# First pass of a graph network: rows picked by two 4-byte products in place of six 2-byte ones, in batches of seven columns, with TensorE's program written out

## The chip, the cores and the metric

The kernel runs on one core of a Trainium2 chip. The metric is device time in microseconds (us) of that core. Three runs of the kernel before gave 4341.06, 4348.09 and 4354.21 us, with a median of 4348.09.

A core has five engines with programs of their own: TensorE (PE) multiplies matrices, VectorE (DVE), ScalarE (ACT) and GpSimd (POOL) compute elementwise, SyncE (SP) starts DMA transfers. POOL here mostly starts indirect DMAs, which gather rows of a DRAM table by an index. Engines meet only by semaphores.

## The reference

Four graph layers follow one another, each as `x = x + layer(relu(layernorm(x)))`, on a graph of 3125 nodes with 128 features and 100000 edges. The change is in the pass over the edges for the first layer:

```python
w = sigmoid(edge_wt)
deg = segment_sum(concat(w, ones), concat(dst, nodes))
dinv = deg ** -0.5
norm = dinv[row_a] * w_a * dinv[col_a]
xw = x @ W_sn
out = segment_sum(norm[:, None] * xw[row_a], col_a) + bias
```

So each edge takes the row of its source node from a table of node rows, scales it by the edge's weight, and adds it to the row of its target node. The second layer does the like with 32 relations; the kernel runs it as a second pass over the same sorted edges.

## The kernel before, in words

The edges are sorted by cell: a cell is a pair of a target tile of 128 nodes and a source window of 256 nodes. Each cell is padded so that a *column* of 128 edges (one on each partition) lies within one cell. There are T = 1120 columns.

`chunk_tables` prepares the passes. Its SP queue writes small tables to DRAM (lines 603 to 609), its TensorE makes the node rows `xw`, DVE scales them by `dinv` into the tile `nodes` (line 728), and then splits `nodes` into three 2-byte parts whose sum is the 4-byte value: a memset and five operations over 3200 elements a partition (lines 732 to 737). The block ends when all of its engines have.

`pass_zero` is the pass that the change is about. Before, it takes the columns in 140 batches of 8. Of a batch, the rows of 4 columns are *picked* on TensorE and those of 4 are *fetched* by indirect DMA (line 847, POOL, one DMA a column, from the table `nodes0` in DRAM). The engines do this for batch b:

- SP loads the source numbers of the picked columns, spread over all partitions (`srcs`, line 815).
- DVE compares them with the partition's number in two halves (`oh_src`, line 883, `one_hot_sources`). That gives 2-byte one-hot matrices: source node by edge. It then makes for every column the matrix edge by target node, with the edge's weight in it (`od`, line 889, `weighted_targets`), once TensorE has scattered batch b-2 (`summed`). Behind that come two or three small steps of another task, the relation weights of the second layer (lines 897 to 904).
- TensorE *gathers* (line 957): for each picked column, two halves of the window by three parts are six products of 128x128 into `r_ps`. The row of the table at which a product starts is a number held in a register, so an instruction that computes an address (named ISA or FUSED_REGOPS in the rows) stands ahead of each product.
- ACT copies `r_ps` to `rows` (line 863).
- TensorE *scatters* (line 964): one product for each column, `od` by row, into `sums`. Both operands are 4 bytes wide. The trace records such a product as two weight loads and two matmuls.
- POOL may start the fetches of batch n once TensorE has summed batch n-4 (`summed` and `NB` = 4).

TensorE's order is: gather batch b+1, scatter the picked columns of b, load the plan of b+2, wait for the fetched rows of b (`landed`), scatter the fetched columns of b. The *plan* is 12 numbers, loaded to registers from SBUF by one TENSOR_LOAD (line 945). Its program is a loop with a body of 20 batches, run 6 times, and that body once more behind it (line 993). POOL's program is written out; ACT, DVE and SP loop over 4 batches.

Of the kernel before, what the change touches and what calls it, by code (L numbers as in the profile page):

```python
# [4 lines left out]
F32 = mybir.dt.float32  # L5
# [7 lines left out]
P = 128  # L13
# [34 lines left out]
RING = 4 * G  # L48
PASS1_LEAD = 25
# [43 lines left out]
def program(nc, A, out):  # L93
    with ExitStack() as ctx:
# [19 lines left out]
        M["wrel"] = sb("wrel", [P, T // (4 * G) - 1, F], F32)  # L114
# [26 lines left out]
        with ExitStack() as passes:  # L141
            M["sorted"] = sb("sorted", [P, T, NR], F32, passes)
            M["nodes"] = sb("nodes", [P, NT, F], F32, passes)
            M["dinv"] = sb("dinv", [P, NT], F32, passes)
            M["index"] = sb("index", [P, DENSE], I32, passes)
            with ExitStack() as split:
                M["parts"] = sb("parts", [P, 3, 2 * NW, F], BF16, split)
                chunk_tables(nc, A, M, D, sem)
                pass_zero(nc, A, M, D, sem)
            relation_tables(nc, M, D, sem)  # L150
            pass_one(nc, A, M, D, sem)
# [408 lines left out]
def chunk_tables(nc, A, M, D, sem):  # L560

    with ExitStack() as ctx:
# [78 lines left out]
        def _(v):  # L641
# [95 lines left out]
            link(nc.vector.tensor_copy(parts[:, 2, 0:NT, :], rest))  # L737

# [34 lines left out]
def pass_zero(nc, A, M, D, sem):  # L773

    with ExitStack() as ctx:
# [3 lines left out]
        QUAD = G // 2  # L779
        STEPS = 2 * NB  # L780
        BATCHES = T // G
        SPAN = 20
        assert T % (SPAN * G) == 0
        LOOPS = T // (NB * G)
        LEAD = 3
        plan = sb("plan", [1, BATCHES + 1, QUAD + G], I32)
        stage = sb("stage", [P, NB, G, NR], F32)
# [4 lines left out]
        fetched = sb("fetched", [P, NB, QUAD, F], F32)  # L792
# [6 lines left out]
        parts = M["parts"][:, :, :, :].rearrange("p k t f -> p (k t f)")  # L799
# [13 lines left out]
        def _(sp):  # L813
            def load(i, b):
                sp.dma_start(srcs[:, b, :], D["src_rows"][bass.ds(i * (NB * G) + b * G, QUAD), :].rearrange("c e -> (c e)")
                             .partition_broadcast(P)).then_inc(src_in[b], 16)
# [4 lines left out]
            by_batch = lambda k: D["tables"][k:k + 1, 0:T].rearrange("o (a r) -> o a r", r=G)  # L821
            sp.dma_start(plan[:, 0:BATCHES, 0:QUAD], by_batch(TILE)[:, :, 0:QUAD]).then_inc(tables_in, 16)
            sp.dma_start(plan[:, 1:BATCHES + 1, QUAD:QUAD + G], by_batch(COLUMN)).then_inc(tables_in, 16)
# [12 lines left out]
        @block.gpsimd  # L836
        def _(pool):
            nc.gpsimd.iota(iota_i[:, :], [[P, 2]], base=0, channel_multiplier=1).then_inc(iota_done, 1)
            pool.wait_ge(index_ready, 1)
            pool.wait_ge(nodes_out, 16)  # L840
            for n in range(BATCHES):
                if n >= NB:
                    pool.wait_ge(summed, n - NB + 1 + LEAD)
                pool.sem_inc(M["seen"], 1)
                for k in range(QUAD):
                    at = n * G + QUAD + k
                    nc.gpsimd.indirect_dma_start(fetched[:, n % NB, k, :], None, D["nodes0"][:, :],  # L847
                                                 bass.IndirectOffsetOnAxis(ap=index[:, at:at + 1], axis=0)
                                                 ).then_inc(landed[n % NB], 16)
            for b in range(NB):  # L850
                pool.wait_ge(landed[b], 16 * QUAD * (BATCHES // NB))

        @block.scalar
        def _(act):
            def stage_batch(i, b):
                nc.scalar.activation(stage[:, b % NB, :, :], M["sorted"][:, bass.ds(i * (NB * G) + b * G, G), :],
# [19 lines left out]
        def _(v):  # L876
# [10 lines left out]
            def weighted_targets(b):  # L887
                for k in range(G):
# [52 lines left out]
        def _(pe):  # L941
            def plan_of(slot, first, last):
# [3 lines left out]
                    flat[0:1, bass.ds(slot * (QUAD + G) + first, last - first)], engines=[mybir.EngineType.PE],  # L946
# [3 lines left out]
            def gather(i, b, tiles):  # L950
                pe.wait_ge(src_ready, i * SPAN + (b + 1))
                if not (isinstance(i, int) and i == 0 and b == 0):
                    pe.wait_ge(rows_out, i * SPAN + b)
# [13 lines left out]
            def body(i, last):  # L967
                now = plan_of(i * SPAN + 1, 0, QUAD + G)
                for b in range(SPAN):
                    tiles, cols = now[0:QUAD], now[QUAD:QUAD + G]  # L970
                    if not (last and b == SPAN - 1):
                        gather(i, b + 1, tiles)
                    pe.wait_ge(rows_out, i * SPAN + (b + 1))
                    pe.wait_ge(dst_ready, i * SPAN + (b + 1))
                    for k in range(QUAD):
                        scatter(b, k, cols[k])
                    if b + 2 < SPAN or b + 1 < SPAN and not last:
                        now = plan_of(i * SPAN + (b + 2), 0, QUAD + G)
                    elif b + 1 < SPAN:
                        now = [None] * QUAD + list(plan_of(i * SPAN + (b + 2), QUAD, QUAD + G))  # L980
                    pe.wait_ge(landed[b % NB], i * (16 * QUAD * SPAN // NB) + (16 * QUAD * (b // NB + 1)))
                    for k in range(QUAD, G):
                        ins = scatter(b, k, cols[k])
                    ins.then_inc(summed, 1)

# [894 lines left out]
```

## Time and profile before

| what | us |
|---|---|
| median of 3 runs | 4348.09 |
| profiled execution | 4355.1 |
| its span | 4353.4 |
| first pass, from the first instruction of its block to DVE's first use of the sums | 1240.6 to 2041.4 |
| TensorE busy over the span | 3216.1 (74%) |
| DVE busy | 3049.6 (70%) |
| POOL busy | 2542.6 (58%) |
| ACT busy | 1215.1 (28%) |

One execution was profiled. In the rows, PE is TensorE's matmuls and PEld its weight loads; PEldq and SPq are instructions of a queue itself (register and branch instructions, DMA issues), which count as no busy time. Times are from the start of the span. "x24" is a count of instructions. Matmuls overlap one another, so that the pace of products is read from the starts of groups and not from the duration of one. The idle time stands in brackets or behind the bar, with what ended it; "issue" is a wait for nothing that the profile shows. The first pass takes about 800 us of the span. A lower number in it is worth its full size, since the next block starts only when all engines have left this one.

### The profile page before, as it was taken

Reading aid. Unit: us, or ns where it says so; the run is one execution under the profiler, and the core shown is the slowest. Engines: PE = TensorE matmul, PEld = TensorE weight load, DVE = VectorE, ACT = ScalarE, POOL = GpSimd, SP = SyncE. Lnnn points to the kernel's source line nnn. Section 1 sums busy time; section 2 is a strip of 40 time slices with the busy share of each in tenths; the row PEclk is TensorE's granted clock in tenths of the full one; section 3 lists DMA queues with packets and bytes.
Section 4 is the critical chain, followed back from the end, with each engine's and each line's share of the span. In section 5 each row is a group of like instructions: output and inputs, shape, how many; then the busy total and the mean of one; then the engine's idle time right before and its main releaser. Section 6 shows DMA issues by size and latency. Waiting matters only on the chain. (4 is left out here: it accounts for less than half of the span.)

```text
span 4353.4 us, 81263 instructions
## 1 busy us (share of the span) xinstructions
PE 3216.1 (74%) x22050; PEld 2502.4 (57%) x22054; DVE 3049.6 (70%) x10649; ACT 1215.1 (28%) x2458; POOL 2542.6 (58%) x2323
## 2 busy tenths in 40 slices
PE   3554544445268888897977889899999698968785
PEld 2222222222147777775436667777777598958775
DVE  9988888888455555566436677888888522289996
ACT  0000000000001111111320123455677300268888
POOL 1577777777446777774017777777775000038876
PEclk9756555555589999999989899999999799989998
DMA  2000000000162333333552234456666377744432
GB/s 81 3 3 3 3 3 3 3 3 3 45 68 70 71 70 71 71 73 48 244 247 69 76 103 127 137 162 172 177 192 183 111 253 241 232 153 146 160 118 68
DMA packets 469405, 442.68 MB, mean 102 GB/s; under 512 B 161584, under 2 KB 425864, under 8 KB 465027
## 3 DMA queue, kind: packets, MB, share of 16 engines
q1 hardware_dynamic: 401027, 347.27, 26.5%
q0 software_dynamic: 68096, 91.43, 9.6%
q8 instruction: 204, 3.34, 0.3%
q14 instruction: 78, 0.64, 0.1%
HBM read 268.13 MB, written 170.34 MB: 101 GB/s over the span
## 5 line engine op out<-in xcount | busy, mean ns | idle before, releaser
L1153 POOL DMA_INDIRECT p_rows<-nodes,index x784 | 814.9, 1039 | 512.3 <-DMA p_releases<-releases 238.1
L395 POOL DMA_INDIRECT records<-stage,pos x784 | 783.1, 999 | 359.5 <-issue 237.8
L1250 PE MATMUL p_banks<-p_one_src,p_weighted_dst 128*128 128x256 f32 x2240 | 734.6, 422 | 0.0
L503 PE MATMUL rank_ps<-oh_cell,rest 128*128 128x328 bf16 x784 | 353.5, 452 | 499.9 <-DVE lin L438 498.5
L847 POOL DMA_INDIRECT p_fetched<-nodes,p_index x560 | 560.8, 1001 | 228.8 <-issue 186.7
L889 DVE TENSOR_SCALAR p_one_dst<-iota_f,p_stage 128x128 f32<-128x128 f32 x1120 | 300.7, 359 | 294.4 <-PE p_sums L964 294.4
L1855 POOL TENSOR_TENSOR hT<-hT,gat_cnt 128x1024 f32<-128x1024 f32 (+2 forms) x88 | 185.8, 2126 | 543.2 <-DVE hT L1750 543.1
L503 PEld LDWEIGHTS rank_ps<-oh_cell,rest 128*128 128x128 bf16 x784 | 104.6, 133 | 640.1 <-issue 571.0
L1177 DVE TENSOR_SCALAR p_one_dst<-iota_f,p_stage 128x128 f32<-128x128 f32 x1120 | 268.9, 284 | 253.7 <-POOLq L1159 98.7
L957 PE MATMUL p_r_ps<-parts,p_oh_src 128*128 x3360 | 409.7, 229 | 38.0 <-issue 19.7
L1255 PEld LDWEIGHTS p_banks<-p_rows,p_weighted_dst 128*128 128x128 f32 x2240 | 342.6, 198 | 128.7 <-issue 102.2
L1255 PE MATMUL p_banks<-p_rows,p_weighted_dst 128*128 x2240 | 363.4, 286 | 60.3 <-issue 59.7
L1247 PE MATMUL p_banks<-p_one_dst,p_one_src 128*128 128x128 bf16 x2240 | 323.2, 225 | 88.8 <-DVE p_weighted_dst L1183 81.4
L957 PEld LDWEIGHTS p_r_ps<-parts,p_oh_src 128*128 128x128 bf16 x3360 | 310.7, 96 | 134.2 <-issue 43.9
L1183 DVE TENSOR_TENSOR p_weighted_dst<-p_one_dst,p_stage 128x512 f32<-128x512 f32 x560 | 383.6, 685 | 0.0
L1123 ACT ACTIVATE p_cell<-p_banks 128x512 f32<-128x512 f32 x325 | 194.0, 597 | 637.3 <-PE p_banks L1250 629.6
L505 PE MATMUL rank_ps<-oh_cell,tri 128*128 128x328 bf16 x784 | 363.8, 465 | 0.0
L1250 PEld LDWEIGHTS p_banks<-p_one_src,p_weighted_dst 128*128 128x128 f32 x2240 | 350.6, 197 | 2.0
L1180 DVE TENSOR_SCALAR p_one_src<-iota_f,p_stage 128x256 f32<-128x256 f32 x1120 | 351.7, 354 | 0.0
L438 DVE CUSTOM_DVE_ANT_0 junk<-oh_cell,rank_ps 128x328 bf16<-128x328 bf16 x784 | 340.2, 486 | 2.9 <-PE rank_ps L505 2.5
L1247 PEld LDWEIGHTS p_banks<-p_one_dst,p_one_src 128*128 128x128 bf16 x2240 | 226.4, 101 | 192.1 <-issue 104.6
L413 DVE TENSOR_SCALAR oh_cell<-iota_cell,stage 128x328 bf16<-128x328 f16 x784 | 196.0, 313 | 157.8 <-ACT stage L375 157.8
(354 smaller groups left out, 5602.5 us busy)
## 6 DMA issues: line engine op xcount, KB each, us to landing
nodes<-rt_y SPq DMA_DIRECT2D x25, 2048.0 KB, 6.3
counts<-p_cell SPq DMA_DIRECT2D x325, 128.0 KB
raw<-p_cell SPq DMA_DIRECT2D x325, 128.0 KB
l_adj<-raw SPq DMA_DIRECT2D x13, 3200.0 KB, 12.3
gcn_cnt<-counts SPq DMA_DIRECT2D x12, 3200.0 KB, 11.9
gat_cnt<-counts SPq DMA_DIRECT2D x25, 1280.0 KB, 5.9
pen<-p_pen SPq DMA_DIRECT2D x325, 64.0 KB
p_srcs<-src_rows SPq DMA_DIRECT2D x140, 128.0 KB, 3.1
```

The costliest lines, as they stand in the source:

```text
L395: nc.gpsimd.indirect_dma_start(D["records"][:, :], bass.IndirectOffsetOnAxis(ap=pos[b][:, k:k + 1], axis=0), stage[:, b, k, 0:NR], None).t ...
L438: last = nc.vector.tensor_tensor_reduce(out=junk[:, k, :], in0=oh[:, q % NG, k, :], in1=acc[k][:, :], scale=1.0, scalar=0.0, op0=ALU.mult, ...
L503: nc.tensor.matmul(acc[k][:, :], M["rest"][0:P, 0:P], oh[:, (q - 1) % NG, k, :], start=False, stop=True, skip_group_check=True)
L505: last = nc.tensor.matmul(acc[k][:, :], M["tri"][0:P, 0:P], oh[:, q % NG, k, :], start=False, stop=True, skip_group_check=True)
L847: nc.gpsimd.indirect_dma_start(fetched[:, n % NB, k, :], None, D["nodes0"][:, :], bass.IndirectOffsetOnAxis(ap=index[:, at:at + 1], axis=0 ...
L957: ins = nc.tensor.matmul(r_ps[:, k, :], oh_src[:, b % 2, half, k * P:k * P + P], parts[:, bass.ds(tiles[k] + (part * 2 * NW + half) * F, F ...
L1153: nc.gpsimd.indirect_dma_start(rows[:, k % RING, :], None, D["nodes1"][:, :], bass.IndirectOffsetOnAxis(ap=M["index"][:, k:k + 1], axis=0) ...
L1180: nc.vector.tensor_scalar(os[:, j, k, :], M["iota_f"][:, :], f(k, S_LOC), None, ALU.is_equal)
L1183: nc.vector.tensor_tensor(weighted[:, j, :, :, :], bcast(od[:, j, :, :].unsqueeze(2), [P, 2, 2, P]), bcast(both.unsqueeze(3), [P, 2, 2, P] ...
L1247: nc.tensor.matmul(banks[:, bass.ds(slots[k] + (SUMS + half * P), P)], short(os[:, j, k, half * P:half * P + P]), short(od[:, j, k, :]), s ...
L1250: nc.tensor.matmul(banks[:, bass.ds(slots[k] + (SUMS + W), W)], weighted[:, j, k, 0, :], os[:, j, k, :], start=False, stop=True, skip_grou ...
L1255: nc.tensor.matmul(banks[:, bass.ds(sums[k], F)], weighted[:, j, k, 1, :], rows_flat[:, bass.ds(at[k] * (F // 64), F)], start=False, stop= ...
```

## The change

- The three parts and their making are gone. The table that is picked from is `nodes` itself, 4 bytes wide, with room for one tile more that is set to zero (`all_nodes`).
- `oh_src` is written 4 bytes wide. A picked column takes two products of 4 bytes in place of six of 2 bytes.
- A batch is 7 columns (`GZ`), 4 picked and 3 fetched. There are 160 batches. Picked columns go from 560 to 640, fetched ones from 560 to 480.
- TensorE's loop is gone: its 160 batches are written out, and the place of the plan in SBUF is a constant.
- `wrel` gets 39 places in place of 34, since DVE's loop makes one relation in each turn and now has 39 turns with such steps.

The order on TensorE, first in the kernel before: from the last picked column of a batch to the gather behind it. ISA rows compute an address, L945 is the plan's load.

```order
L964 MATMUL p_sums<-p_rows,p_one_dst 128x128
L945 ISA
L945 TENSOR_LOAD p_plan
L981 ISA
L964 ISA
L964 MATMUL p_sums<-p_fetched,p_one_dst 128x128
```

The same place in the changed kernel:

```order
L952 MATMUL p_sums<-p_rows,p_one_dst 128x128
L935 TENSOR_LOAD p_plan
L952 ISA
L952 MATMUL p_sums<-p_fetched,p_one_dst 128x128
L952 ISA
```

The load stays at its place; the two address instructions around it have gone, as the place of the plan and the count that is waited for are constants.

On DVE, from the node rows to the first two batches of the first pass, before (L733 to L737 make the parts, L883 is `oh_src`, L889 `od`):

```order
L728 TENSOR_SCALAR nodes<-ct_pps,dinv 128x128 x25
L732 MEMSET parts 128x3x64
L733 CAST parts<-nodes 128x3200
L734 TENSOR_TENSOR hT<-nodes,parts 128x3200
L735 CAST parts<-hT 128x3200
L736 TENSOR_TENSOR hT<-hT,parts 128x3200
L737 CAST parts<-hT 128x3200
L562 UNCONDITIONAL_BRANCH
L875 UNCONDITIONAL_BRANCH
L920 CAST p_index<-sorted 128x1120
```

The same place in the changed kernel:

```order
L726 MEMSET nodes 128x128
L729 TENSOR_SCALAR nodes<-ct_pps,dinv 128x128 x25
L562 UNCONDITIONAL_BRANCH
L865 UNCONDITIONAL_BRANCH
L910 CAST p_index<-sorted 128x1120
L912 CAST p_iota_p<-p_iota_i 128x2
L913 MEMSET p_wcomp 128x312
```

The memset moves ahead of the node rows, and nothing follows them in the block. Within a batch DVE's rows stay in order; `od` has 7 instructions in place of 8.

The diff, cut:

```diff
+GZ, QUAD = 7, 4
...
-        M["wrel"] = sb("wrel", [P, T // (4 * G) - 1, F], F32)
+        M["wrel"] = sb("wrel", [P, T // (4 * GZ) - 1, F], F32)
...
-            M["nodes"] = sb("nodes", [P, NT, F], F32, passes)
+            M["all_nodes"] = sb("nodes", [P, 2 * NW, F], F32, passes)
+            M["nodes"] = M["all_nodes"][:, 0:NT, :]
...
+            nc.vector.memset(M["all_nodes"][:, NT:2 * NW, :], 0.0)
             for t in range(NT):
                 v.wait_ge(pr_done, t + 1)
                 nc.vector.tensor_scalar(M["nodes"][:, t, :], pps[t % 2][:, :], M["dinv"][:, t:t + 1], None,
                                         ALU.mult).then_inc(pr_taken, 1)
-            v.wait_ge(pr_taken, NT)
-            parts, rest = M["parts"], M["hT"][:, :, :]
-            nc.vector.memset(parts[:, :, NT:2 * NW, :], 0.0)
-            link(nc.vector.tensor_copy(parts[:, 0, 0:NT, :], M["nodes"][:, :, :]))
-            link(nc.vector.tensor_tensor(rest, M["nodes"][:, :, :], parts[:, 0, 0:NT, :], ALU.subtract))
-            link(nc.vector.tensor_copy(parts[:, 1, 0:NT, :], rest))
-            link(nc.vector.tensor_tensor(rest, rest, parts[:, 1, 0:NT, :], ALU.subtract))
-            link(nc.vector.tensor_copy(parts[:, 2, 0:NT, :], rest))
...
-        QUAD = G // 2
-        BATCHES = T // G
-        SPAN = 20
+        BATCHES = T // GZ
...
-        oh_src = sb("oh_src", [P, 2, 2, QUAD * P], BF16)
-        od = sb("one_dst", [P, 2, G, P], F32)
+        oh_src = sb("oh_src", [P, 2, 2, QUAD * P], F32)
+        od = sb("one_dst", [P, 2, GZ, P], F32)
...
-                for k in range(QUAD):
-                    at = n * G + QUAD + k
+                for k in range(GZ - QUAD):
+                    at = n * GZ + QUAD + k
                     nc.gpsimd.indirect_dma_start(fetched[:, n % NB, k, :], None, D["nodes0"][:, :],
...
                     for half in range(2):
-                        for part in range(3):
-                            ins = nc.tensor.matmul(r_ps[:, k, :], oh_src[:, b % 2, half, k * P:k * P + P],
-                                                   parts[:, bass.ds(tiles[k] + (part * 2 * NW + half) * F, F)],
-                                                   start=(half + part == 0), stop=(half == 1 and part == 2))
+                        ins = nc.tensor.matmul(r_ps[:, k, :], oh_src[:, b % 2, half, k * P:k * P + P],
+                                               table[:, bass.ds(tiles[k] + half * F, F)], start=(half == 0), stop=(half == 1))
...
-            gather(0, 0, plan_of(0, 0, QUAD))
-            with pe.Fori(0, BATCHES // SPAN - 1) as i:
-                body(i, False)
-            body(BATCHES // SPAN - 1, True)
+            gather(0, plan_of(0, 0, QUAD))
+            now = plan_of(1, 0, QUAD + GZ)
+            for b in range(BATCHES):
+                tiles, cols = now[0:QUAD], now[QUAD:QUAD + GZ]
+                if b + 1 < BATCHES:
+                    gather(b + 1, tiles)
+                pe.wait_ge(rows_out, b + 1)
+                pe.wait_ge(dst_ready, b + 1)
+                for k in range(QUAD):
+                    scatter(b, k, cols[k])
...
+                pe.wait_ge(landed[b % NB], 16 * (GZ - QUAD) * (b // NB + 1))
+                for k in range(QUAD, GZ):
+                    ins = scatter(b, k, cols[k])
+                ins.then_inc(summed, 1)
```

## Rows read from the trace of the kernel before

**Rows 1.** Two stretches: length, busy (count) PE, PEld, DVE, ACT, POOL, PEclk, DMA, GB/s.

```profile
400.00:600.00 200.00, 99.98 (x461) 54.02 (x462) 164.03 (x807) 5.50 (x19) 153.22 (x154) 0.56 0.03 3
1300.00:2000.00 700.00, 632.24 (x4969) 510.14 (x4968) 415.94 (x1523) 92.10 (x248) 498.42 (x496) 0.98 0.35 71
```

**Rows 2.** Timeline, two batches of the first pass: start us, us, engine, line, count [idle].

```profile
1581.72 2.92 PE L957 MATMUL p_r_ps<-parts,p_oh_src 128*128 x24
1581.99 2.14 DVE L889 TENSOR_SCALAR p_one_dst<-iota_f,p_stage 128x128 f32<-128x128 f32 x8 [2.20 <-PE p_sums L964]
...
1584.68 1.15 PE L964 MATMUL p_sums<-p_rows,p_one_dst 128*128 128x128 f32 x8
1584.69 0.63 DVE L883 TENSOR_SCALAR p_oh_src<-p_srcs,p_iota_p 128x512 bf16<-128x512 bf16 x2
...
1585.52 0.95 POOL L847 DMA_INDIRECT p_fetched<-nodes,p_index  x1 [0.30 <-issue]
...
1586.16 1.15 PE L964 MATMUL p_sums<-p_fetched,p_one_dst 128*128 128x128 f32 x8 [0.33 <-issue]
...
1587.15 2.85 PE L957 MATMUL p_r_ps<-parts,p_oh_src 128*128 x24
1587.42 2.14 DVE L889 TENSOR_SCALAR p_one_dst<-iota_f,p_stage 128x128 f32<-128x128 f32 x8 [2.10 <-PE p_sums L964]
...
1591.06 0.62 DVE L883 TENSOR_SCALAR p_oh_src<-p_srcs,p_iota_p 128x512 bf16<-128x512 bf16 x2 [0.24 <-issue]
```

**Rows 3.** Timeline, the last batch of a loop body and the next.

```profile
1596.49 1.06 PE L964 MATMUL p_sums<-p_fetched,p_one_dst 128*128 128x128 f32 x8
...
1602.40 1.87 PE L957 MATMUL p_r_ps<-parts,p_oh_src 128*128 x13 [4.85 <-issue]
```

**Rows 4.** The plan's load by its line (ns min/median/max), and four products at 1570.71.

```profile
L945 PEldq TENSOR_LOAD <-p_plan x141: 522/848/870, 1251.2 to 2037.7; - x141
...
1570.71 0.39 PE L957 MATMUL p_r_ps<-parts,p_oh_src 128*128 x4
```

**Rows 5.** The fetches: groups of both passes, then line L847 alone, ns min/median/max.

```profile
L847 POOL DMA_INDIRECT p_fetched<-nodes,p_index x560 | 560.8, 1001 | 228.8 <-issue 186.7
...
L1153 POOL DMA_INDIRECT p_rows<-nodes,index x784 | 814.9, 1039 | 512.3 <-DMA p_releases<-releases 238.1
...
L847 POOL DMA_INDIRECT p_fetched<-nodes,p_index x559: 948/955/1246, 1250.0 to 2029.4; - x187
...
DMA to landing us min/median/max: 2.4/3.2/6.4
```

**Rows 6.** Groups by shape on DVE: busy us, mean ns | idle.

```profile
L883 DVE TENSOR_SCALAR p_oh_src<-p_srcs,p_iota_p 128x512 bf16<-128x512 bf16 x280 | 88.1, 356 | 20.2 <-DMA p_wcomp<-in_L_gnn_w_comp 12.2 <-issue 8.0
...
L1180 DVE TENSOR_SCALAR p_one_src<-iota_f,p_stage 128x256 f32<-128x256 f32 x1120 | 351.7, 354 | 0.0
...
L324 DVE CAST edge<-w_bf 128x784 f32<-128x784 bf16 x3 | 2.5, 842 | 0.1
```

**Rows 7.** Where the first pass starts and ends: timeline, and SP's last table by its line.

```profile
1218.37 3.22 SPq L609 DMA_DIRECT2D src_rows<-ct_src_t  x1
...
DMA to landing us min/median/max: 16.4/16.4/16.4
...
1227.56 1.76 DVE L733 CAST parts<-nodes 128x3200 bf16<-128x3200 f32 x1
...
1238.27 1.83 DVE L737 CAST parts<-hT 128x3200 bf16<-128x3200 f32 x1
1240.58 0.38 SPq L818 DMA_DIRECT2D nodes<-nodes  x1
...
1248.73 1.01 POOL L847 DMA_INDIRECT p_fetched<-nodes,p_index  x1 [8.00 <-DMA nodes<-nodes]
...
1255.28 3.41 PE L957 MATMUL p_r_ps<-parts,p_oh_src 128*128 x24 [11.35 <-DVE p_oh_src L883]
...
2041.41 3.49 DVE L934 TENSOR_TENSOR hT<-p_sums,nodes 128x3200 f32<-128x3200 f32 x1 [4.52 <-PE p_sums L964]
```

More of the change, by code:

```diff
@@ L142, in program @@
             M["sorted"] = sb("sorted", [P, T, NR], F32, passes)
-            M["nodes"] = sb("nodes", [P, NT, F], F32, passes)
+            M["all_nodes"] = sb("nodes", [P, 2 * NW, F], F32, passes)
+            M["nodes"] = M["all_nodes"][:, 0:NT, :]
             M["dinv"] = sb("dinv", [P, NT], F32, passes)
             M["index"] = sb("index", [P, DENSE], I32, passes)
[L146 to L149, printed above, removed]
+            chunk_tables(nc, A, M, D, sem)
+            pass_zero(nc, A, M, D, sem)
             relation_tables(nc, M, D, sem)
@@ L778, in pass_zero @@
         NB = 4
-        QUAD = G // 2
         STEPS = 2 * NB
-        BATCHES = T // G
-        SPAN = 20
-        assert T % (SPAN * G) == 0
-        LOOPS = T // (NB * G)
+        BATCHES = T // GZ
+        assert T % (NB * GZ) == 0
+        LOOPS = T // (NB * GZ)
         LEAD = 3
-        plan = sb("plan", [1, BATCHES + 1, QUAD + G], I32)
-        stage = sb("stage", [P, NB, G, NR], F32)
+        plan = sb("plan", [1, BATCHES + 1, QUAD + GZ], I32)
+        stage = sb("stage", [P, NB, GZ, NR], F32)
         srcs = sb("srcs", [P, NB, QUAD * P], BF16)
-        oh_src = sb("oh_src", [P, 2, 2, QUAD * P], BF16)
-        od = sb("one_dst", [P, 2, G, P], F32)
+        oh_src = sb("oh_src", [P, 2, 2, QUAD * P], F32)
+        od = sb("one_dst", [P, 2, GZ, P], F32)
         rows = sb("rows", [P, 2, QUAD, F], F32)
-        fetched = sb("fetched", [P, NB, QUAD, F], F32)
+        fetched = sb("fetched", [P, NB, GZ - QUAD, F], F32)
         index = sb("index", [P, T], I32)
@@ L798, in pass_zero @@
         assert (NT - 1) * F == (NW - 1) * 2 * F
-        parts = M["parts"][:, :, :, :].rearrange("p k t f -> p (k t f)")
+        table = M["all_nodes"][:, :, :].rearrange("p t f -> p (t f)")
         xc, sq = M["hT"], M["nodes"]
@@ L850, in _ @@
             for b in range(NB):
-                pool.wait_ge(landed[b], 16 * QUAD * (BATCHES // NB))
+                pool.wait_ge(landed[b], 16 * (GZ - QUAD) * (BATCHES // NB))
         @block.scalar
@@ L855, in stage_batch @@
             def stage_batch(i, b):
-                nc.scalar.activation(stage[:, b % NB, :, :], M["sorted"][:, bass.ds(i * (NB * G) + b * G, G), :],
+                nc.scalar.activation(stage[:, b % NB, :, :], M["sorted"][:, bass.ds(i * (NB * GZ) + b * GZ, GZ), :],
                                      ACT.Copy).then_inc(stage_ready, 1)
@@ L887, in weighted_targets @@
             def weighted_targets(b):
-                for k in range(G):
+                for k in range(GZ):
                     ins = nc.vector.tensor_scalar(od[:, b % 2, k, :], M["iota_f"][:, 0:P], stage[:, b, k, D_LOC:D_LOC + 1],
@@ L945, in plan_of, with gather @@
                 return nc.values_load_multi_w_load_instructions(
-                    flat[0:1, bass.ds(slot * (QUAD + G) + first, last - first)], engines=[mybir.EngineType.PE],
+                    flat[0:1, slot * (QUAD + GZ) + first:slot * (QUAD + GZ) + last], engines=[mybir.EngineType.PE],
                     min_val=0, max_val=(NT - 1) * F, skip_runtime_bounds_check_because=
                     "chunk_tables derives every entry from a count of cells that is between 1 and CELLS")[1]
[L950 to L953, printed above, removed]
+            def gather(b, tiles):
+                pe.wait_ge(src_ready, b + 1)
+                if b:
+                    pe.wait_ge(rows_out, b)
                 for k in range(QUAD):
                     for half in range(2):
-                        for part in range(3):
-                            ins = nc.tensor.matmul(r_ps[:, k, :], oh_src[:, b % 2, half, k * P:k * P + P],
-                                                   parts[:, bass.ds(tiles[k] + (part * 2 * NW + half) * F, F)],
-                                                   start=(half + part == 0), stop=(half == 1 and part == 2))
+                        ins = nc.tensor.matmul(r_ps[:, k, :], oh_src[:, b % 2, half, k * P:k * P + P],
+                                               table[:, bass.ds(tiles[k] + half * F, F)], start=(half == 0), stop=(half == 1))
                 ins.then_inc(gathered, 1)
@@ L965, in scatter @@
                                         skip_group_check=True)
[L967 to L984, printed above, removed]
             pe.sem_inc(gathered, LEAD)
```

10 lines of the change are left out of this document (7 added, 3 removed).

## The prediction

> **What bounds the kernel now.** I read the busy time by stretches first, since the change touches one stage: of the first pass, 1300 to 2000 us keeps TensorE busy for 632 of 700 us, at a granted clock of 0.98 (the upper of its two levels, 2.4 GHz), with DVE at 416 and POOL at 498 [rows 1]. TensorE is the bound by that view, but a busy share doesn't say what sets its pace. The timeline does. A gather starts at 1581.72 and the next at 1587.15: a batch of 8 columns takes 5.43 us. It is 24 short products from 1581.72 to 1584.68 (2.96 us, 0.123 each), then four 4-byte products and a stall until 1586.16 (1.48), then four more until 1587.15 (0.99, or 0.248 each) [rows 2].
>
> Three things in it are not work of the array. First, four of the short products fit in 0.39 us where they are issued in a burst behind queued 4-byte ones [rows 4], so that one needs under 0.10 us. The 0.123 of a whole gather is the pace at which TensorE's queue can compute an address and issue. A 4-byte product is longer than that. Its pace: a group of eight records is 1.15 long and the next group starts 0.99 after it, so the last record reaches 0.16 past that start [rows 2]; a group that follows without a stall is 1.06 long [rows 3]; (1.06 - 0.16)/4 = 0.225 us, and 0.248 with the restart behind a stall. Second, the stall (1.48 - 0.99 = 0.49) is the plan's load: a TENSOR_LOAD takes 0.848 us on the queue [rows 4], and the queue is only a few products ahead when it reaches it. Third, at the end of a loop body TensorE finishes its last batch at 1597.4 and sits idle until 1602.40, 4.85 us [rows 3]; there are 6 such jumps.
>
> POOL is next. A fetch costs 1001 ns, and the idle time before it that waits for no one is 186.7/560 = 0.33 us, together 1.33; four make 5.3 of the 5.43 us of a batch [rows 5]. It hardly waits for TensorE (228.8 - 186.7 = 42 us in all), so it has almost nothing to spare either.
>
> **The change, part by part.** I count from the block's start at 1240.58 to 2041.41, where DVE takes the sums: 800.8 us [rows 7].
>
> *The parts.* The making of them runs on DVE from 1227.56 to 1238.27 + 1.83 = 1240.10, and the next block starts 0.5 us later. It is not all gain. SP waits in the same block for its last table, issued at 1218.37 and landed 16.4 us later, at 1234.8 [rows 7]. With the same 0.5 behind it the block would end at 1235.3. The gain is 5.3 us, not the 12.7 that DVE sheds. The memset of one tile lies ahead of the node rows, under waits for TensorE: nothing.
>
> *TensorE.* A batch becomes 8 + 4 + 3 = 15 products of 4 bytes. At 0.225 the array needs 3.4 us, and at 0.248 3.7. The queue needs 15 x 0.123 + 0.85 = 2.7 us and some waits. So it gets ahead by 0.1 us with each product, 1.2 us over the twelve that stand before the load, and the load is hidden. (In the kernel before nothing could hide it, as the queue itself set the pace.) The six jumps go. Written out code should stream as well as the body of 20 batches did: of the 68 us in which TensorE was idle from 1300 to 2000, five jumps of 4.85 and some 129 plan stalls of 0.33 [rows 2] make 67, so nothing else in it waited for code, and a batch now holds fewer instructions. TensorE alone would then take 160 x 3.4 = 544 to 160 x 3.7 = 592 us.
>
> By the Trainium skill, FP8 and Floating Point Precision, section TensorE Precision Notes, a full 4-byte product is four passes through the array. By count of passes a picked column goes from 6 to 8, and picking gets dearer. The trace agrees on the array (0.225 against two or more short ones) and shows why it need not matter: the six cost 6 x 0.123 = 0.74 us by issue, the two 0.45 to 0.50.
>
> *DVE.* `od` loses one of eight (2.14/8 = 0.27 us). `oh_src` is written 4 bytes wide: 512 elements of 2 bytes cost 356 ns, 256 of 4 bytes cost 354 [rows 6]. The 4-byte rate is at most 1.76/3200 = 0.55 ns an element, from a cast whose sides differ in width [rows 7]; 256 more elements are 0.14 us, twice a batch 0.28. So the two edits cancel. From the start of `od` to the end of `oh_src` a batch takes 1584.69 + 0.63 - 1581.99 = 3.33 us, and one in four, at DVE's loop edge, 1591.06 + 0.62 - 1587.42 = 4.26 [rows 2]: mean 3.56, or 570 us in all. It can run beside TensorE, as `od` is two deep. The other end: the cast from 2 to 4 bytes of 784 elements took 842 ns [rows 6], 1.07 each, though it writes with gaps; at that rate 256 + 256 elements cost 0.43 more each, 0.86 a batch. I take the first, since the contiguous mixed cast is the nearer row.
>
> By the Trainium skill, VectorE: DVE Perf Modes, section What auto-detection actually checks, a one-source operation with both sides in SBUF takes the two-port double rate whatever the widths. That speaks for the first end; no row here has a contiguous 2-byte source and 4-byte result.
>
> *POOL.* 480 fetches in place of 560, three a batch. This is now the longest: 3 x 1.33 = 4.0 us against 3.4 to 3.7 for TensorE and 3.6 for DVE. What is the pace when nobody is waited for? Below: 0.95 + 0.30 = 1.25 to 1.26, as the fetch at 1585.52 [rows 2]. Above: fetches are longer while DVE runs its `od`, up to 1246 ns, and in the second pass, where DVE is denser, their mean is 1039 ns; with 0.33 that is 1.37 [rows 5]. DVE will be busy for 3.6 of 4 us. I take 1.34. The first fetch starts 8.2 us after the block [rows 7], the last 479 x 1.34 = 641.9 later, it lands 3.2 after that [rows 5], three products and the hand to DVE are 1.1: 654.4 us. Against 800.8 that saves 146.4.
>
> *Others.* ACT copies 0.6 and stages 0.25 us of work in 4; SP loads one table a batch; both wait. The 39 turns of relation weights in place of 34 are in DVE's mean.
>
> Sum: 146.4 + 5.3 = 151.7 us. The profiled execution took 4355.1 (span 4353.4), 7 above the median of the runs; it would become 4203.4, and a median run 4348.1 - 151.7 = 4196.4. What follows the pass is unchanged and starts when DVE has the sums.
>
> **Rivals.**
> - *TensorE stays the bound.* The plan's load stays in the open and products keep the restart pace: 8 x 0.248 = 1.98 for the gather, 1.48 with the stall, and 3 x 0.248 = 0.74, together 4.20 us. 14.7 us to the first gather [rows 7] + 672 + 1.1 = 688; saved 113 + 5 = 118: 4230. For it: 0.248 is what most groups show. Against: both parts of it come from the stall.
> - *DVE becomes the bound*, with `oh_src` at one element a cycle: 3.56 - 0.27 + 0.86 = 4.15 us a batch, 664 + 15 + 5 = 684; saved 117 + 5 = 122: 4226. For it the row at 842 ns, against it the cast at 1.76 us.
> - *Fetches keep to their best pace*, 1.26 us: 8.2 + 603.5 + 4.3 = 616; saved 185 + 5 = 190: 4158. For it, half of all fetches take 955 ns or less; against it, DVE would have to stay out of the way.
> - *The clock falls* (the other side). TensorE will now wait for fetches in every batch. In 400 to 600 us it was busy for half of the time and the granted clock was 0.56 [rows 1]; near the lower level (1.2 GHz) a product costs 0.45 us, a batch 6.7, the pass 15 + 1075: 4348 + 289 - 5 = 4632. It turns slower than before from (800.8 + 5.3 - 15)/160 = 4.9 us a batch or 0.33 a product. Against it: busy would be 3.4 of 4.0 us, near the 0.90 at which the clock was 0.98.
>
> **How the numbers follow.** POOL as the bound at 1.30 to 1.37 has 0.57, and these two paces give 4177 and 4211; TensorE 0.14; DVE 0.14; the best pace 0.10; the clock 0.03; 0.02 for what I don't see. The likeliest gives 4196. The range of 4155 to 4240 takes in all but the clock and some of the edges. A change of less than 0.3% (13 us) can't be told from none here: faster 0.96, same 0.01, slower 0.03.
>
> **What would show it.** In the changed profile: the first fetch to the last at 1.34 us apart, with TensorE's scatter of fetched rows idle for a DMA in most batches; the gather's 16 records some 1.8 to 2.0 us; no stall at the plan's load; no gap near 4.85 us; `oh_src` near 0.49 us; the pass's block starting about 5 us earlier. A mean of `oh_src` near 0.78, fetches waiting for TensorE each batch, or a PEclk below 0.9 in the pass would make the prediction wrong.

## The result and the profile after

| | median us | range | runs |
|---|---|---|---|
| before | 4347.47 | 4341.06 to 4354.21 | 6 |
| after | 4323.94 | 4320.72 to 4329.37 | 6 |

The ratio is 0.9944, with a 95% interval of 0.9932 to 0.9956. The change saves 23.5 us, or 0.56%. The forecast was 4196 us, in a range of 4155 to 4240: the sign is right, but less than a sixth of the gain is there.

The pass did get shorter. Its block now starts at 1232.5 (1240.6 before) and DVE takes the sums at 2015.15 (2041.41 before), as the timeline of the changed kernel shows. Columns are start, duration, engine, line.

```profile
1232.48 0.38 SPq L808 DMA_DIRECT2D nodes<-nodes  x1
...
1232.53 1.19 DVE L910 CAST p_index<-sorted 128x1120 int32<-128x1120 f32 x1 [4.92 <-PEq L562]
...
2015.15 3.49 DVE L924 TENSOR_TENSOR hT<-p_sums,nodes 128x3200 f32<-128x3200 f32 x1 [2.96 <-PE p_sums L952]
```

So the pass takes 782.7 us where 800.8 stood and 654.4 was forecast. One stretch of the pass, to lay beside the second of [rows 1] (busy and count of PE, PEld, DVE, ACT, POOL, then PEclk):

```profile
1300.00:2000.00 700.00, 531.94 (x4381) 502.51 (x4381) 486.22 (x1641) 107.24 (x291) 436.27 (x439) 1.00 0.31 69
```

TensorE fell from 632 to 532 of 700 us, at a granted clock of 1.00 (before 0.98), the upper of its two levels. POOL fell from 498 to 436. DVE rose from 416 to 486. No engine is busy for more than 76% of the time, so none is "full", and still the pass is hardly faster. By the forecast POOL was to be the bound, with one fetch after another. The group of its fetches, to lay beside the first row of [rows 5] (busy us, mean ns | idle before, what ended most of it), says that it isn't:

```profile
L837 POOL DMA_INDIRECT p_fetched<-nodes,p_index x480 | 478.6, 997 | 294.2 <-PE p_sums L952 172.7
...
  PE p_sums L952: 172.7, 115
  issue: 113.6, 364
...
DMA to landing us min/median/max: 2.4/2.9/4.7
```

A fetch costs about what was forecast (997 ns and 113.6/364 = 0.31 us of idle time of its own, 1.31 in all, for 1.34), but POOL sat idle for 172.7 us, 115 times, until TensorE had scattered. Before, it waited for TensorE for hardly 42 us in all. So the question is what TensorE does. Two batches of its timeline and the start of a third (idle time in brackets), to lay beside [rows 2]:

```profile
1601.78 0.93 PE L952 MATMUL p_sums<-p_fetched,p_one_dst 128*128 128x128 f32 x6 [1.28 <-issue]
...
1602.55 1.95 PE L946 MATMUL p_r_ps<-nodes,p_oh_src 128*128 x16
...
1603.50 1.01 POOL L837 DMA_INDIRECT p_fetched<-nodes,p_index  x1 [1.26 <-PE p_sums L952]
...
1604.34 1.06 PE L952 MATMUL p_sums<-p_rows,p_one_dst 128*128 128x128 f32 x8
...
1606.57 0.93 PE L952 MATMUL p_sums<-p_fetched,p_one_dst 128*128 128x128 f32 x6 [1.18 <-issue]
...
1607.34 1.95 PE L946 MATMUL p_r_ps<-nodes,p_oh_src 128*128 x16
...
1609.12 1.06 PE L952 MATMUL p_sums<-p_rows,p_one_dst 128*128 128x128 f32 x8
...
1610.02 0.91 PE L952 MATMUL p_sums<-p_fetched,p_one_dst 128*128 128x128 f32 x6
...
1611.87 2.05 PE L946 MATMUL p_r_ps<-nodes,p_oh_src 128*128 x16 [0.94 <-DVE p_oh_src L873]
```

A gather starts at 1602.55 and the next at 1607.34: 4.79 us, where 4.0 was forecast. It is 1.79 for the gather, 0.89 for the scatter of picked rows, then a hole, then 0.77 for the three fetched ones. The hole is between the picked and the fetched columns: 1.34 us by the starts, 1.18 of them idle, in which the array waited for no DMA and no engine ("issue"). That is where TensorE's queue loads the plan. POOL's fetch at 1603.50 waits for `p_sums` for 1.26 us because of the hole at 1601.78. The load itself, to lay beside [rows 4] (min/median/max in ns, then the starts of the first and the last):

```profile
L935 PEldq TENSOR_LOAD <-p_plan x161: 523/2633/2665, 1243.6 to 2011.3; - x161
...
L935 PEldq TENSOR_LOAD <-p_plan x2: 1325/1978/2631, 1603.8 to 1608.5; - x2
```

It takes 2.633 us, where 0.848 stood in [rows 4] and 0.85 in the forecast. Before, the load was of 12 numbers; now it is of 11. A load of fewer numbers takes three times as long. The second row holds two loads that follow one another: one of 2631 ns, which starts at 1603.8 and so ends at 1606.4, just before the fetched columns at 1606.57, and one of 1325 ns. Through the whole pass every fourth load is a short one, and its batch has no hole: at 1610.02 the fetched columns follow at once. A slot of the plan is now 11 numbers, or 44 bytes, so only every fourth slot starts on a multiple of 16 bytes, counted from the plan's start; before, at 48 bytes, every slot did. The minimum of 523 is the first load, of 4 numbers from slot 0.

The good batches bring little, as TensorE then waits for DVE's `oh_src`: the row at 1611.87 is a gather that began 0.94 us late for it. DVE had waited for TensorE before, and had steps of the relation weights in between.

### The profile page after: what moved, and what is told of

It reads as the page before. It is cut to its first block and busy times, and to the rows that moved or that the text cites. A ratio compares the mean times of both kernels' runs of the same rounds, so it can differ in the third digit from the quotient of the medians.

```text
span 4323.1 us, 77693 instructions
## 1 busy us (share of the span) xinstructions
PE 3095.5 (72%) x21250; PEld 2487.7 (58%) x21254; DVE 3110.8 (72%) x10729; ACT 1228.6 (28%) x2498; POOL 2458.5 (57%) x2243
## 5 line engine op out<-in xcount | busy, mean ns | idle before, releaser
L837 POOL DMA_INDIRECT p_fetched<-nodes,p_index x480 | 478.6, 997 | 294.2 <-PE p_sums L952 172.7
L946 PE MATMUL p_r_ps<-nodes,p_oh_src 128*128 x2560 | 319.4, 278 | 46.7 <-DVE p_oh_src L873 45.7
L946 PEld LDWEIGHTS p_r_ps<-nodes,p_oh_src 128*128 128x128 f32 x2560 | 301.7, 194 | 55.1 <-issue 55.1
L375 ACT ACTIVATE stage<-edge 128x104 f32 (+1 forms) x98 | 28.0, 289 | 975.0 <-DMA records<-stage,pos 968.8
```

## Experiments

Each kernel was timed against runs of the kernel before on the same chip (medians 4350 to 4360 us), so ratios are the thing to compare: the changed kernel's is 0.9944. Where a difference between two kernels stands in us, it is the difference of their ratios, taken of 4350 us.

**The plan on 48-byte slots.** The changed kernel, with one number of padding to a slot, loaded with the others. The edit also sets the padding to zero once, ahead of the batches, and lets TensorE wait for that. Cut:

```diff
-        plan = sb("plan", [1, BATCHES + 1, QUAD + GZ], I32)
+        PW = 12
+        plan = sb("plan", [1, BATCHES + 1, PW], I32)
...
-                    flat[0:1, slot * (QUAD + GZ) + first:slot * (QUAD + GZ) + last], engines=[mybir.EngineType.PE],
+                    flat[0:1, slot * PW + first:slot * PW + last], engines=[mybir.EngineType.PE],
...
-            now = plan_of(1, 0, QUAD + GZ)
+            now = plan_of(1, 0, PW)
```

> The changed kernel with each batch's plan padded to 12 numbers (48 bytes in place of 44) and all 12 loaded; nothing else differs. Theory A (a load of registers is quick only where it starts on 16 bytes, and only in groups of four numbers; else each number costs about 0.2 us): the load falls from 2.63 to 0.85 us, the stall of 1.2 to 1.5 us behind the picked columns goes, POOL becomes the bound at 1.34 us a fetch as forecast, and the first pass falls from 782.7 to about 655 us: 4324 - 128 = 4196 us. Rival B (the load is slow because TensorE's program is written out, or because 4-byte products keep the queue busy): the load stays at 2.6 us and the time at 4324. Rival C (the load is cured but DVE or the fetches hold the pass at more than 4.3 us a batch): 4240 to 4290.

Measured: 4199.8 us (4195.95 to 4200.68), ratio 0.9648 [0.9635, 0.9661]: 0.0296 below the changed kernel's, or 129 us, by four bytes a slot. It is within 4 us of the forecast's 4196, and faster than both kernels. The load and the fetches of the whole pass, then 1300 to 1800 us:

```profile
L937 PEldq TENSOR_LOAD <-p_plan x161: 525/847/1077, 1246.3 to 1871.3; - x161
...
L838 POOL DMA_INDIRECT p_fetched<-nodes,p_index x480 | 484.6, 1010 | 154.2 <-issue 131.3
...
1300.00:1800.00 500.00, 456.77 (x3856) 439.66 (x3855) 432.67 (x1446) 94.12 (x256) 384.01 (x381) 1.00 0.39 85
...
L948 PE MATMUL p_r_ps<-nodes,p_oh_src 128*128 x2063 | 258.9, 279 | 24.8 <-DVE p_oh_src L874 24.5
...
L954 PE MATMUL p_sums<-p_fetched,p_one_dst 128*128 128x128 f32 x769 | 111.2, 281 | 18.5 <-DMA p_fetched<-nodes,p_index 18.1
...
1881.55 3.49 DVE L926 TENSOR_TENSOR hT<-p_sums,nodes 128x3200 f32<-128x3200 f32 x1 [9.29 <-PE p_sums L954]
```

The load is 0.847 us again, though it brings one number more. Of POOL's idle time little is left that waits for anyone (154.2 in all, 131.3 of it "issue"), so POOL is the bound again. The pass, whose block starts at 1235.2, takes 646.4 us (654.4 forecast). TensorE waits for `p_oh_src` for 24.5 and for fetched rows for 18.1 of 500 us, and DVE is busy for 432.7 of them: both are close behind.

**The same slots, 11 numbers loaded.** It tells the place of a load from its size.

```diff
-            now = plan_of(1, 0, PW)
+            now = plan_of(1, 0, QUAD + GZ)
```

> The same padding, but only the 11 numbers in use are loaded: each load starts on 16 bytes, its length is no multiple of four. Theory A: 1.33 us each, as every fourth load of the changed kernel (two groups of four and three single ones); that still hides behind queued products, so the time is that of the padded kernel within 0.3%. If only the start counted: 0.85 us. If only the length counted: 2.63 us and about 4324.

Measured: 4194.4 us, ratio 0.9642 [0.9627, 0.9657], no different from the one above.

```profile
L937 PEldq TENSOR_LOAD <-p_plan x161: 522/1317/1337, 1245.9 to 1876.2; - x161
```

So 11 numbers take 1.317 us from a multiple of 16 bytes and 2.633 elsewhere, and 12 numbers 0.847. At 1.317 the load is still hidden. The place is what decides this case; after it counts whether the numbers fill groups of four.

**The kernel before, with its plan moved by four bytes.** It has 12 numbers in 48-byte slots, all now off the multiple of 16.

```diff
-        plan = sb("plan", [1, BATCHES + 1, QUAD + G], I32)
+        plan_room = sb("plan", [1, 4 + (BATCHES + 1) * (QUAD + G)], I32)
+        plan = plan_room[:, 1:1 + (BATCHES + 1) * (QUAD + G)].rearrange("o (a n) -> o a n", n=QUAD + G)
```

> The kernel before, with its plan moved by one number (4 bytes) in SBUF and nothing else changed. Theory A: its 12 numbers no longer start on 16 bytes, the load goes from 0.85 to about 2.8 us, the stall grows by 2.0 us in each of 140 batches, less what the six jumps hide: 4347 + 270 = 4617 us. Rival B (written-out code or 4-byte products make the load slow): unchanged at 4347.

Measured, in one run: 4632.7 us, 279 more than the kernel before beside it. Nothing but the address is changed. That the time is the clock rival's 4632 is chance.

```profile
L946 PEldq TENSOR_LOAD <-p_plan x104: 1193/2870/2905, 1248.0 to 2041.4; - x104
...
1509.66 1.15 PE L965 MATMUL p_sums<-p_fetched,p_one_dst 128*128 128x128 f32 x8 [2.50 <-issue]
...
1300.00:1800.00 500.00, 340.16 (x2595) 295.72 (x2595) 216.63 (x794) 47.62 (x129) 263.77 (x260) 0.83 0.25 52
```

The load takes 2.87 us (the least, 1193 ns, is the one of 4 numbers), 2.02 more than in the kernel before; 140 batches make that 283 us. The stall behind the picked columns is 2.50 us where [rows 2] has 0.33. The granted clock fell with it, to 0.83. The mechanism doesn't hang on the change. It shows too that the plan's own start lies on such a multiple, since moving it made every load slow.

**Was it the unrolling or the picks?** Three kernels split the change. First, the changed kernel (44-byte slots) with the loop of bodies of 20 kept; the body runs 7 times, and once more behind the loop. Cut:

```diff
+            gather(0, 0, plan_of(0, 0, QUAD))
+            with pe.Fori(0, BATCHES // SPAN - 1) as i:
+                body(i, False)
+            body(BATCHES // SPAN - 1, True)
```

> The changed kernel with its plan of 44 bytes a batch, but with TensorE's loop kept (body of 20 batches, 7 jumps). Theory A: here TensorE's own queue is the bound (4.79 us a batch, of which the load is 2.63), so nothing covers the jumps: 7 x 4.4 = 31 us more than the changed kernel, 4350 to 4360 us, no faster than the kernel before. Rival: jumps are covered as in the padded kernel, 4325 to 4330.

Measured: 4358.3 us (10 runs), ratio 1.0002 [0.9992, 1.0011]. As forecast: without the unrolling the change brings nothing. But the reason forecast, seven jumps of 4.4 us, is not what the trace shows:

```profile
1294.80 0.93 PE L955 MATMUL p_sums<-p_fetched,p_one_dst 128*128 128x128 f32 x6 [1.47 <-issue]
...
1299.89 0.93 PE L955 MATMUL p_sums<-p_fetched,p_one_dst 128*128 128x128 f32 x6 [1.48 <-issue]
...
1350.39 2.05 PE L949 MATMUL p_r_ps<-nodes,p_oh_src 128*128 x16 [1.81 <-issue]
...
L938 PEldq FUSED_REGOPS  x133: 51/51/51, 1252.3 to 1934.0; - x133
```

At the jump the idle time is 1.81 us, not 4.85 as in [rows 3], and there are six such rows, not seven. The stall of an ordinary batch is 1.47 to 1.48, against 1.18 and 1.28 in the rows of the changed kernel above. By the starts of the gathers, a batch takes 4.93 or 4.94 us on average in each of the seven looped bodies, jumps taken in, and 4.80 in the last body, which stands behind the loop and is written out, the same as the changed kernel's 4.80. So 0.14 us a batch over 140 batches, 20 us, are lost in the loop, most of it spread over its batches. A looped body counts its addresses and waits from the loop's number, on the queue that is the bound here: the last row is an instruction of 51 ns ahead of the plan's load that the written-out program lacks, and an ALU_OP (140 of them, 32 ns) stands ahead of each looped gather. Each moves what is behind it by some 0.1 us, which fits the 0.14; no run took one of them out.

The same loop in the padded kernel, where the queue is not the bound:

> Padded and loaded as 12, but with TensorE's loop kept (a body of 20 batches, 7 jumps of some 4.85 us). Theory A with POOL as the bound: TensorE makes up a jump at 0.5 us a batch while POOL goes on fetching up to four batches ahead, so the loop costs nothing that can be measured (within 0.3% of the padded kernel). Rival: where TensorE is the bound each jump is paid, 7 x 4.5 = 31 us more.

Measured: 4199.9 us, ratio 0.9646 [0.9633, 0.966]. The loop costs nothing there. Unrolling is worth 25 us or none, by what bounds the batch.

Second, the 4-byte picks alone, in the kernel before with its batches of 8, its 48-byte slots and its loop (the edits to the picks and the parts are those of the change):

> The kernel before with one part of the change alone: rows picked by two 4-byte products and no parts made. Batches of 8 (4 picked, 4 fetched), the plan of 12 numbers and the loop stay. Theory A: TensorE would need 3.6 to 3.8 us a batch, but POOL's four fetches take 4 x 1.31 = 5.2, so the pass goes from 801 to 8 + 560 x 1.31 + 4 = 746 and with the earlier start 4290 to 4300 us, 45% of what the padded kernel gains. Rival (picks are all of the gain, fetches are no bound): 4200 or less.

Measured: 4294.6 us, ratio 0.9853 [0.9834, 0.9873]. Between 1300 and 1800 us:

```profile
L839 POOL DMA_INDIRECT p_fetched<-nodes,p_index x387 | 382.9, 989 | 117.9 <-issue 105.7 <-PE p_sums L954 12.2
...
L954 PE MATMUL p_sums<-p_fetched,p_one_dst 128*128 128x128 f32 x776 | 113.1, 290 | 107.9 <-DMA p_fetched<-nodes,p_index 107.6
```

TensorE now waits for fetched rows (107.6 of 500 us), and POOL for next to no one: four fetches a batch are the bound, 5.2 us. The picks alone, in 48-byte slots, beat the whole change.

Third, the padded kernel (batches of 4 + 3, written out) with the six short products and the making of the parts kept:

> The padded kernel with its rows picked by six short products as before (and the parts made): batches of 4 picked and 3 fetched columns, program written out. Theory A: the gather's pace is set by issue, 24 x 0.123 = 2.96 us, so that a batch takes 2.96 + 1.48 + 0.74 = 5.2 us, the pass 160 x 5.2 + 15 = 845: 4390 to 4400 us, slower than before by 1%. The share of fetches alone gives nothing. Rival (fewer fetches a batch are the gain): 4250 to 4300.

Measured: 4393.6 us, ratio 1.0081 [1.0064, 1.0098]. The new batches need the cheaper picks: they move columns from POOL to TensorE, the bound. Together, on slots of 48 bytes, the two give 3.5%.

**What bounds the padded kernel?** One of its three fetches was left out:

```diff
-                for k in range(GZ - QUAD):
+                for k in range(GZ - QUAD - 1):
```

> The padded kernel with only two of the three fetches of a batch made (the third column takes the second's rows: a part of the rows is left out). Theory A (POOL is the bound of the padded kernel): POOL's load falls to 2.6 us a batch, DVE and TensorE remain at 3.6: the pass goes from 646 to about 596, 4150 us. Rival D (DVE, busy for 87% there, is the bound already): within 0.3% of the padded kernel, 4190 to 4205.

Measured: 4178.9 us, ratio 0.9586 [0.957, 0.9602], between the two forecasts. A third of POOL's work less gives 27 us: the pass takes 620 us, or 3.8 a batch by the starts of the gathers, and TensorE and DVE wait for each other in turns. Between 1300 and 1800 us:

```profile
L838 POOL DMA_INDIRECT p_fetched<-nodes,p_index x264 | 265.2, 1004 | 233.5 <-PE p_sums L954 186.8 <-issue 46.7
L948 PE MATMUL p_r_ps<-nodes,p_oh_src 128*128 x2115 | 264.3, 278 | 39.2 <-DVE p_oh_src L874 39.2
L880 DVE TENSOR_SCALAR p_one_dst<-iota_f,p_stage 128x128 f32<-128x128 f32 x924 | 249.0, 355 | 45.6 <-PE p_sums L954 44.8
```

TensorE waits for `p_oh_src` 39.2 us, DVE for `p_sums` 44.8, POOL for `p_sums` 186.8. Then the relation weights on DVE were left out, with all three fetches made, and last both the weights and the third fetch:

> The padded kernel without the nine small DVE steps that make the relation weights of the second layer (left out, the weights are zero). DVE's work falls from about 3.5 to 2.7 us a batch; POOL's three fetches stay. Theory A (POOL at 4.0 us a batch is the bound, DVE and TensorE follow at 3.8): no more than 0.3% off the padded kernel, 4185 to 4205 us, with fetches at most a little shorter as DVE's writes are fewer. Rival D (DVE is the bound): 0.85 us less in most of 160 batches, 4100 or less.

Measured: 4224.5 us, ratio 0.9708 [0.9692, 0.9724], which was a miss: 4185 to 4205 was expected. It is 26 us slower than the padded kernel though DVE does less.

> The padded kernel with both left out: the relation weights on DVE, and the third fetch of each batch (its column takes the second's rows). If what held the kernel with two fetches at 3.8 us a batch was DVE, TensorE's 15 products at 0.225 = 3.4 us are now the bound: 160 x 3.4 + 20 = 564 us in place of 620, 4120 us. If it was TensorE's own pace: no change from the kernel with two fetches, 4170 to 4180.

Measured: 4105.2 us, ratio 0.9436 [0.942, 0.9452]. The pass is 556 us, 3.4 a batch by the starts of the gathers, with TensorE busy for 486 of 500: DVE, not TensorE, had held the run with two fetches. The fetches behind these results, first without relation weights, over the whole pass:

```profile
L838 POOL DMA_INDIRECT p_fetched<-nodes,p_index x480 | 524.5, 1093 | 154.2 <-issue 134.7
...
1601.01 1.32 POOL L838 DMA_INDIRECT p_fetched<-nodes,p_index  x1 [0.30 <-issue]
...
1601.33 0.88 DVE L874 TENSOR_SCALAR p_oh_src<-p_srcs,p_iota_p 128x512 f32<-128x512 bf16 x2
...
1602.64 0.95 POOL L838 DMA_INDIRECT p_fetched<-nodes,p_index  x1 [0.30 <-issue]
```

And those of the kernel without both, between 1300 and 1800 us:

```profile
L838 POOL DMA_INDIRECT p_fetched<-nodes,p_index x286 | 382.6, 1338 | 97.7 <-issue 95.7 <-PE p_sums L954 2.1
```

A fetch is 1093 ns on average in the first of the two and 1338 in the second, against 1010 in the padded kernel, and 0.95 us at its best. In the rows of the first, the one at 1601.01 lies across an `oh_src` (L874) and takes 1.32; the next takes 0.95. Two kernels asked which of DVE's operations does that. Both start from the one without relation weights; in one `oh_src` is cut to 16 of 512 columns, in the other `od` to 16 of 128:

```diff
-                    ins = nc.vector.tensor_scalar(oh_src[:, b % 2, half, :], srcs[:, b, :], iota_p[:, half:half + 1], None,
+                    ins = nc.vector.tensor_scalar(oh_src[:, b % 2, half, 0:16], srcs[:, b, 0:16], iota_p[:, half:half + 1], None,
```

> The padded kernel without relation weights (e9_pad12_no_rel, 4224.5 us, three fetches of 1.40 us a batch), in which DVE now writes only 16 of the 512 columns of each oh_src, twice a batch (the rest stays zero, so the picked rows are not the reference's). Question: which of DVE's operations lengthens the fetches. Theory A: oh_src does, since over the fetches of e9 in 1300 to 1800 us the distance to the next fetch grew by 0.50 ns for each ns of oh_src beside it and by none for od. Then the pace falls from 1.40 to near its best, 1.26 to 1.28 us: 3 x 0.13 x 160 = 62 us less, about 4160 us. Theory B: any DVE operation beside a fetch does. DVE's work of 2.9 us a batch lengthens the three fetches by 0.42 in all, so 0.8 us of it less gives 0.12 a batch or 19 us: 4205.

> The same kernel (e9_pad12_no_rel, 4224.5 us) with oh_src whole, but with only 16 of the 128 columns of each of the seven od written (the rest stays zero, so the sums are not the reference's). Theory A (oh_src alone lengthens the fetches): the same 1.40 us, 4220 to 4230 us. Theory B (any DVE operation does): od falls from 1.9 to some 0.6 us a batch, 1.3 of 2.9 us of DVE's work less, 0.19 us a batch or 30 us: 4195. A third way: DVE makes oh_src at another time against the fetches, and the pace changes with it either way by a few per cent, 1.28 to 1.45, 4165 to 4250.

Measured: 4177.5 us, ratio 0.9593 [0.9577, 0.9609], with the short `oh_src`, and 4224.0, ratio 0.9700 [0.9684, 0.9716], with the short `od`. The fetches by line (min/median/max in ns), with the short `oh_src`

```profile
L838 POOL DMA_INDIRECT p_fetched<-nodes,p_index x480: 947/952/1057, 1246.3 to 1851.4; - x160
```

and with the short `od`:

```profile
L838 POOL DMA_INDIRECT p_fetched<-nodes,p_index x480: 947/952/1672, 1245.3 to 1897.9; - x160
```

With the short `oh_src` no fetch is longer than 1.06 us, and their distance is 1.26, though DVE still writes seven `od` a batch. With the short `od` single fetches still reach 1.67. So in the kernel without relation weights it is `oh_src` that lengthens fetches, and `od` doesn't. The pass went from 684.7 to 623.2 us with the one (61, as theory A has it) and to 668.8 with the other. Not all of it shows in the time (50 us by the ratios, and 3): in both of these traces the pass starts some 8 us later than without the edit and what follows it is 4 to 7 us longer, and no edit touches either. The 16 us by which the short `od` shortens the pass are not explained.

An `oh_src` beside a fetch is not enough, either. Between 1300 and 1800 us, some 40% of the fetches lie beside one in the padded kernel and in the one without relation weights alike, but 18 are longer than 1.25 us in the first and 72 in the second (none of them clear of an `oh_src`). In the changed kernel a third lie beside one in that stretch, and none takes more than 1.07 us. So the moment seems to count, and which moments do is open; that the relation weights move `oh_src` to a better one is a guess. Nor is `oh_src` alone in it: in the kernel before, fetches beside steps of the relation weights and no `oh_src` take up to 1.25 us.

By the Trainium skill, SBUF — State Buffer, section 🔬 SBUF: two separate sides, a DVE operation in a two-port mode keeps GpSimd from writing the descriptors of its DMAs. The runs agree for `oh_src`. By the rule `od`, a one-source operation in SBUF as well, should do the same, and here it does not. No run tried what else sets the two apart, such as the length of the operation or the width of its source.

## Why the forecast missed, step by step

- **The step that failed is the plan's load in the TensorE term**, "the queue needs 15 x 0.123 + 0.85 = 2.7 us". The 0.85 was the row of a 12-number load from 48-byte slots, put on an 11-number load from 44-byte slots. It measured 2.63. With that number the same reckoning gives the result. The queue needs 15 x 0.123 + 2.63 = 4.5 us and some waits, more than the array's 3.4 and POOL's 4.0, so the queue is the bound, at 4.80 on average. Seen from the array: the queue gets ahead by 1.2 us before the load, so 2.63 - 1.2 = 1.4 us stay open, where the starts in the rows leave 1.34 (1.18 of it idle); with 3.35 for 15 products and 0.1 for the restart behind it that is the 4.79 of the rows. "The load is hidden" failed by that price alone: at 0.85 it is hidden (padded kernel), and at 1.32 too.
- *The rival "TensorE stays the bound"* (4230, chance 0.14) is what happened, by its mechanism: the load in the open. Its price again took 0.848, and so it too was far off, at 4.20 us a batch.
- *The product at 0.225 us* held: 16 records of a gather start 1.79 before the scatter, 0.224 for each product. The queue's 0.123 was not contradicted.
- *POOL at 1.34 a fetch, a pass of 654 us* was right where it could show: 1.315 and 646 in the padded kernel. By the traces its pass is 8 us shorter than forecast and what follows it 2 us longer than in the kernel before, so a few us of the nearness to 4196 are luck. As the forecast said, DVE's work lengthens fetches; that one operation can do it, `oh_src`, was not seen.
- *DVE.* `oh_src` was forecast near 0.49 and is 480 ns by median (488 on average, below; 356 in [rows 6]): a 2-byte source with a 4-byte result keeps the rate of the first end. The mean batch of 3.56 was low; with two fetches 3.8 showed.

```profile
L873 DVE TENSOR_SCALAR p_oh_src<-p_srcs,p_iota_p 128x512 f32<-128x512 bf16 x320 | 142.8, 488 | 17.9 <-DMA p_wcomp<-in_L_gnn_w_comp 12.0 <-issue 6.0
```

- *The parts, 5.3 us.* The pass starts 8.1 earlier, but SP's first load of the block before it was already 4.1 earlier (1162.48, before 1166.54), and this the change doesn't touch. That leaves 4.0 for the parts, between two traces. It is not a measured gain: from the same load to the pass take 70.0 to 78.4 us in the traces of the kernels that make no parts (76.3 in the padded one), and 74.0 to 78.4 in those that make them. That SP's last table would end the block is right: it was issued at 1215.48 and landed 16.6 us later, at 1232.1, the pass starts 0.4 behind that, and DVE idled for 4.92 us. The timeline of SP, first in the changed kernel:

```profile
1162.48 0.35 SPq L597 DMA_DIRECT2D ct_w_sn<-in_L_gnn_weight  x1
...
1215.48 3.50 SPq L609 DMA_DIRECT2D src_rows<-ct_src_t  x1
```

The same in the kernel before:

```profile
1166.54 0.36 SPq L597 DMA_DIRECT2D ct_w_sn<-in_L_gnn_weight  x1
```

- *The jumps.* No gap near 4.85 is left. The trace of the kernel before has five of them, not six (at 1374, 1488, 1602, 1716 and 1830 us), since the body behind the loop follows without one. In the changed kernel's looped form the cost was another: 0.14 us a batch, 20 of the 25 us that the unrolling gives.
- *The clock* stayed at a granted 1.00; with more stall it did fall (0.83 in the kernel with the moved plan).
- "What would show it" named the right signs: a stall at the plan's load, and fetches waiting for TensorE in most batches. Both came.

Of the forecast's 152 us, 128 were missing. Where they went is then settled: adding four bytes to a slot brings 129 back.

## What to carry to other kernels

A load of numbers from SBUF to registers has to be priced by its place as well as its count. When an edit changes the width of a table's row, look at what the new stride does to every address that an engine's queue reads, and pad the row. A duration of a row may be used for a changed instruction only where size, start and stride are the same, and a gap on a busy engine that waits for nothing is read on its queue. What a loop or an edit of two halves is worth depends on what bounds the batch: here the same unrolling gave 25 us or none, and the new batches made the kernel slower without the cheaper picks.

## What the runs showed of the hardware

- Register loads on TensorE's queue, in ns by median: 12 numbers from a multiple of 16 bytes 847, 11 numbers 1317, 4 numbers 523; elsewhere 12 numbers 2870, 11 numbers 2633, 4 numbers 1193. An estimate that fits all six: 0.36 us, and 0.16 for each full group of four from a multiple of 16 bytes, or 0.21 for each number outside one. In the changed kernel slots 4, 8 and 12 bytes off were all slow, three of every four loads.
- By the Trainium skill, Runtime: NRT & Kernel Launch, section Instruction fetch mechanics, a TENSOR_LOAD costs about 200 ns a register even in bulk. There the registers are loaded from HBM, here from SBUF. The trace agrees for numbers outside a group (0.21) and differs for groups, where four cost 0.16; the measurement decides.
- An `oh_src` of 480 ns beside an indirect DMA's issue can take it from 0.95 to 1.3 us and more, up to 1.78, but does so at some moments only; `od` operations of 355 ns beside it don't, and cut to 16 columns `oh_src` doesn't either.
- Leaving out work of an engine that is not the bound made the kernel slower (ratio 0.9648 to 0.9708): the fetches that set the pace got longer (1010 to 1093 ns), and all those over 1.25 us lie beside an `oh_src` (72 in place of 18, between 1300 and 1800 us).
